# A four-block transformer-like network on eight cores: the in-order programs of the four compute engines in the second and third block are interleaved in another order

**Profile.** The page is one execution under the profiler, slowest core; times in us unless marked ns, Lnnn a source line. Parts: engine busy times, 40 slices in busy tenths (PEclk is TensorE's granted clock), DMA queues, the critical chain, the costliest instruction groups (busy, mean ns, idle before and its releaser), DMA issues.

```text
span 1087.0 us, 6199 instructions; the slowest of 8 cores (1079.9 to 1087.0 us)
## 1 busy us (share of the span) xinstructions
PE 635.3 (58%) x2072; PEld 345.6 (32%) x2072; DVE 776.9 (71%) x856; ACT 615.2 (57%) x462; POOL 236.3 (22%) x96
## 2 busy tenths in 40 slices
PE   3711111259999959571379999884326686402278
PEld 1200000144566644341136666352101334100045
DVE  4699999866499999994385844968848496842432
ACT  1762222014776525200259998689757999999401
POOL 0224444302024344340030110113103030311000
PEclk9855555567999978786569999998556688656589
DMA  8000000020122100003702228000170700000000
GB/s 258 0 0 0 0 0 0 1 78 1 39 78 78 39 1 0 1 0 86 127 19 59 78 58 97 1 1 0 58 78 0 77 1 20 1 0 0 0 1 19
DMA packets 18287, 36.76 MB, mean 34 GB/s; under 512 B 2104, under 2 KB 12864, under 8 KB 17872
## 3 DMA queue, kind: packets, MB, share of 16 engines
q1 hardware_dynamic: 18256, 36.38, 15.6%
HBM read 32.17 MB, written 4.19 MB: 33 GB/s over the span
## 4 chain that ended last, share of the span: by engine, by line
PE 22%; ACT 11%; DVE 11%; issue 4%; DMA 1%; POOL 1%; SPq 1%; DVEq 0%; ACTq 0%
PE pb L1225 5%; PE pb L1237 5%; DVE n_c L821 3%; ACT score L1061 3%; ACT score L1056 3%; PE pb L1253 3%; DVE score L807 2%; PE pb L1270 2%; ACT score L1051 2%; PE pb L1322 2%; PE pb L1263 2%; DVE score L814 1%; ACT log_m L1040 1%; ACT score L1066 1%; DMA k_stack<-qk_parts 1%
## 5 line engine op out<-in xcount | busy, mean ns | idle before, releaser
L1107 POOL TENSOR_TENSOR score<-score,log_m 128x2048 f32<-128x2048 f32 x16 | 72.8, 4547 | 387.1 <-ACT score L1042 387.1
L974 ACT ACTIVATE decay<-delta_dx,neg_a 128x511 f32<-128x511 f32 x128 | 81.7, 709 | 129.9 <-DVE state L610 127.4
L610 DVE TENSOR_TENSOR_SCAN state<-decay,state 128x2048 f32<-128x2048 f32 x32 | 142.0, 4439 | 0.8
L97 ACT ACT_TABLE_LOAD x65 | 83.4, 1283 | 76.6 <-PEq L399 74.8
L1237 PE MATMUL pb<-w,h 128*128 128x256 f32 x512 | 114.9, 379 | 0.0
L1225 PE MATMUL pb<-mt,w 128*128 128x512 f32 x256 | 114.8, 596 | 0.0
L821 DVE TENSOR_REDUCE n_c<-score 128x4 f32<-128x2048 f32 x32 | 72.1, 2277 | 46.7 <-ACT score L1066 46.7
L1094 POOL TENSOR_TENSOR y<-y,state 128x1024 f32<-128x1024 f32 x30 | 71.0, 2366 | 151.6 <-DVE state L610 151.6
L1237 PEld LDWEIGHTS pb<-w,h 128*128 128x128 f32 x512 | 97.2, 190 | 19.8 <-issue 5.9
L1322 PE MATMUL pb<-score,v_n 128*32 128x512 f32 x256 | 40.3, 788 | 108.1 <-DVE v_n L834 108.1
L1091 POOL TENSOR_TENSOR y<-y,state 128x1024 f32<-128x1024 f32 x30 | 70.8, 2362 | 85.5 <-DVE state L617 84.1
(11 more groups left out here) (173 smaller groups left out, 1055.5 us busy)
## 6 DMA issues: line engine op xcount, KB each, us to landing
w<-in_w SPq DMA_DIRECT2D x32, 512.0 KB, 3.6
q_stack<-qk_parts SPq DMA_DIRECT2D x32, 128.0 KB, 8.9
k_stack<-qk_parts SPq DMA_DIRECT2D x32, 128.0 KB, 9.6
qk_parts<-w_in_xa SPq DMA_DIRECT2D x1, 1536.0 KB, 5.5
qk_parts<-qk_part SPq DMA_DIRECT2D x1, 1536.0 KB, 5.5
w_in_xa<-in_x SPq DMA_DIRECT2D x2, 512.0 KB, 4.5
w_in_xa<-in_w_in SPq DMA_DIRECT2D x1, 1024.0 KB, 7.5
out<-x_res SPq DMA_DIRECT2D x2, 512.0 KB, 3.0
```

The lines of the kernel that those rows point to most:

```text
L97: self.act.preload_act_table_set(name)
L610: dve.tensor_tensor_scan(out=flat, data0=decay[:, n % 2].rearrange("p c t -> p (c t)"), data1=flat, initial=0.0, op0=ALU.mult, op1=ALU.add ...
L974: last = act.activation(decay[:, n % 2, c, 1:], delta[:, c, 1:], ACT.Exp, scale=neg_a[:, c, n:n + 1])
```

**Starting point.**

| | before |
|---|---|
| median time (lowest to highest of 3) | 1087.84 us (1086.57 to 1087.96) |
| span of the profiled execution, slowest core | 1087.0 us |
| spans of the 8 cores | 1079.9 to 1087.0 us |
| DVE (VectorE) busy | 776.9 us, 71% |
| PE (TensorE) busy | 635.3 us, 58% |
| ACT (ScalarE) busy | 615.2 us, 57% |
| POOL (GpSimd) busy | 236.3 us, 22% |

**Computes.**

```python
x = x + mamba_moe(layernorm(x))     # reads below
x = x + ffn(layernorm(x))
x = x + attention(layernorm(x))
x = x + ffn(layernorm(x))

def mamba_moe(x):                   # D=256, DI=512, 16 states, 8 experts, top 2
    h = x + mamba(ln(x))            # conv, silu, softplus, a scan over 512 tokens for 16 states
    m = ln(h)
    w = top2_weights(softmax(m @ router_w.T))
    return h + sum(w[..., e] * (silu(m @ w1[e].T + b1[e]) @ w2[e].T + b2[e]) for e in range(8))

def ffn(x):                         # int32 weights / 127, hidden 768
    return (silu(x @ wg.T) * (x @ wu.T)) @ wd.T

def attention(x):                   # 16 heads of 16
    q, k, v = heads(x @ w_qkv.T + b_qkv); q, k = l2norm(q), l2norm(k)
    cos = q @ k.T                                              # 512 x 512 for each head
    s = (1 + arccos(clip(cos, -1 + 1e-7, 1 - 1e-7))) ** -3.2
    p = s / (s.sum(-1) * s.sum(-2))  # row and column sums; then rows normalised
    return (p / p.sum(-1)) @ v @ w_out.T + b_out
```

**Modification.** Only the strings of `WEAVE` change, on all four engines in both blocks. No instruction, semaphore wait, buffer or order within a stream is changed; what changes is how the steps of the streams alternate in each engine's list. The other form of writing the strings (brackets, other line breaks, the order of the keys) means nothing.

```diff
--- before.py
+++ after.py
@@ -153,27 +153,31 @@
 
 WEAVE = {
     "second": {
-        "dve": "x1 l1 x1 l1 x1 l1 x1 l1 x1 l5 x1 l6 x10 l3 x5 l1 x1 l3 x5 l1 x1 l3 x5 l1 x1 l3 x5 l1 x1 l4 x6 l3 "
-               "x5 l1 x1 l1 x1 l1 x1 l1 x1 l1 x1 l1 x1 l6 x10 l1 x2 l2 x2 l2 x2 l1 x1 l1 x1 l1 x1 l1 x1 l2 x2 l1 "
-               "x1 l2 x3 l1 x2 l1 x3 ",
-        "act": "x1 l1 x1 l1 x1 l17 x2 l5 x1 l1 x1 l1 x1 l2 x1 l1 x1 l2 x1 l2 x1 l1 x4 l1 x2 l3 x3 ",
-        "pe": "x2 l1 x1 l7 x1 l3 x12 l2 x4 l1 x3 l1 x2 l1 x5 l1 x1 l1 x5 l1 x1 l1 x4 l1 x2 l1 x4 l1 x2 l1 x4 l1 "
-               "x1 l1 x5 l1 x2 l1 x4 l1 x2 l1 x1 l2 x2 l1 x1 l1 x4 l1 x1 l1 x5 l1 x1 l1 x3 l3 x1 l1 x2 l1 x2 l1 "
-               "x2 ",
-        "pool": "l15 x1 l1 x3 l1 ",
+        "dve": ("x1 l1 x1 l2 x1 l1 x1 l4 x1 l1 x2 l1 x1 l2 x1 l2 x1 l3 x2 l2 x3 l1 x3 l1 x2 l1 x1 l1 x1 "
+               "l1 x1 l1 x2 l1 x2 l2 x2 l1 x4 l3 x2 l1 x3 l1 x1 l1 x1 l1 x3 l2 x2 l2 x3 l1 x2 l1 x1 l1 "
+               "x1 l1 x1 l1 x2 l1 x1 l1 x2 l1 x1 l1 x4 l3 x1 l1 x1 l1 x4 l2 x2 l1 x4 l1 x1 l1 x1 l2 x1 "
+               "l1 x10 l4 "),
+        "act": ("x1 l2 x2 l18 x1 l4 x1 l1 x1 l2 x2 l3 x2 l1 x1 l3 x5 l1 x2 l1 x1 l2 x2 "),
+        "pool": ("l15 x1 l1 x3 l1 "),
+        "pe": ("x2 l7 x1 l2 x4 l2 x3 l2 x5 l1 x5 l2 x3 l1 x4 l1 x2 l1 x3 l1 x4 l1 x1 l1 x6 l1 x2 l1 x3 "
+               "l2 x6 l1 x2 l1 x3 l2 x6 l2 x4 l2 x2 l1 x1 l1 x6 l1 x2 l1 x1 l1 x4 l2 x2 l1 x3 l1 x2 l1 "),
     },
     "third": {
-        "pe": "m3 x1 m3 x1 m7 x2 m2 x1 m1 x1 m2 x1 m2 x1 m2 x3 m2 x1 m2 x1 m2 x1 m2 x1 m1 x1 m1 x52 o1 m2 o1 m1 "
-               "x1 m2 x1 m2 x1 m2 x3 m1 x1 m2 x3 m2 x1 m2 x2 m2 x4 o1 m5 x1 m2 o1 x1 m2 x1 m2 x1 m2 x1 m1 x2 o3 "
-               "m2 o1 m30 x3 m2 x12 o1 x1 m2 x1 m2 x1 m2 x1 m2 o1 m8 o1 m14 o5 x19 ",
-        "dve": "x1 m1 x1 m5 x1 m5 x1 a2 x1 m2 x1 m2 x1 m1 x1 m2 x1 m2 a2 x2 m1 x1 m1 x1 m2 x1 m4 x1 m3 x1 m1 x10 "
-               "o1 x1 o2 x2 o1 x2 o1 x1 o1 a2 x6 a2 x17 o1 m1 x1 m2 o1 x1 m2 o1 x1 m2 o1 x2 m1 x1 m1 x1 m1 o1 x1 "
-               "a2 m2 o1 x3 m2 o1 x2 m2 x1 o1 a2 x5 m5 x1 m2 o1 x1 m2 o1 x1 m2 x2 m2 x2 m2 o1 x2 m1 x1 o1 x1 o2 "
-               "a2 x1 o1 x1 a2 x2 o10 m16 a2 m9 a2 m7 o1 x6 o1 x2 o1 x2 o1 x1 o2 a2 x3 o1 x3 a2 m2 o1 m2 x2 m4 x3 "
-               "m8 o7 a2 m7 a2 m9 o8 a2 o2 a2 o8 x21 ",
-        "act": "x2 a1 x1 a4 x1 a1 x1 a3 x1 a2 x1 a3 x1 a2 x1 a3 x1 a2 x1 a3 x1 a2 x7 a5 x1 a7 x1 a19 x1 a5 x7 a34 "
-               "x8 ",
-        "pool": "a11 x4 a21 ",
+        "dve": ("x1 a1 x1 m5 x2 m2 x1 m2 x1 m2 x2 m1 x1 m1 x2 m2 a1 x2 a1 m1 x3 m1 x1 a1 m3 x2 m1 x2 m1 "
+               "x4 m1 x1 m1 x3 m1 x1 m1 x3 o1 a1 o1 m1 x3 m1 x1 m1 a1 o1 m1 x1 o1 x1 m1 x1 m1 x2 o2 a1 "
+               "x4 a1 x10 o1 m2 x1 m1 o1 x1 o1 m1 x1 m1 x2 m1 x1 m1 x1 o1 m2 x1 m1 x3 o1 m2 x2 a1 x1 a2 "
+               "m1 o2 m3 o1 x4 m1 x1 a1 x1 o1 m2 x1 m1 x1 m2 x2 m2 x4 m1 x1 m2 x1 o1 m3 x1 m1 a1 m1 x1 "
+               "a1 o2 a1 o1 x1 a1 o4 m2 o1 m7 a1 m2 o1 m5 o1 a1 o4 a2 m1 o1 m4 o1 x2 m9 a1 o1 m1 x1 o1 "
+               "m1 a1 o2 a2 o1 a1 o1 m1 x1 m2 x2 m1 x1 m1 o1 m3 o2 m6 a1 m2 a1 o1 x1 o1 a1 o2 x1 o1 x1 "
+               "m2 o1 m7 o2 m2 a1 m2 x1 m1 a2 m2 x1 a1 x1 o4 x1 o3 x3 o1 x1 o5 x3 o2 x22 "),
+        "act": ("x3 a2 x1 a1 x1 a5 x2 a4 x1 a3 x1 a1 x1 a2 x1 a3 x2 a2 x3 a1 x1 a1 x2 a3 x1 a6 x1 a27 x1 "
+               "a2 x1 a1 x1 a6 x1 a2 x1 a6 x1 a2 x1 a8 x1 a8 x8 "),
+        "pool": ("a11 x3 a1 x1 a20 "),
+        "pe": ("m2 x1 m3 x1 m2 x1 m2 x2 m2 x1 m1 x1 m1 x2 m2 x2 m1 x4 m1 x3 m1 x1 m1 x2 m1 x1 m1 x3 m2 "
+               "x4 m2 x1 m1 x5 m1 x8 m1 x1 m1 x1 m1 x3 m1 x2 m1 x18 m2 o1 x1 m2 o1 x3 m1 x1 m2 x3 m1 x1 "
+               "m2 x1 m1 x1 m1 x2 m2 x2 m1 x1 m1 x1 o1 m3 x2 m2 x1 m1 x1 m2 x1 m1 o1 m4 x1 m2 x1 m1 o1 "
+               "m2 o1 m15 o1 m4 o1 x1 m1 x1 m12 o1 m1 x1 m2 x2 m4 x1 m1 o1 m1 x1 m1 x1 m4 o1 m5 x2 o1 m2 "
+               "x1 m9 x1 o1 x3 o1 x4 o2 x19 "),
     },
 }
 
```

**Effect.** New time over old: 0.9638, so faster.

| | before | after |
|---|---|---|
| median time | 1087.31 us (4 runs, 1086.57 to 1087.96) | 1047.31 us (4 runs, 1046.82 to 1056.13) |
| ratio, 95% interval | | 0.9638 (0.9581 to 0.9695) |
| span of the profiled execution, slowest core | 1087.0 us | 1045.0 us |
| spans of the 8 cores | 1079.9 to 1087.0 us | 1039.1 to 1045.0 us |
| DVE / PE / ACT busy | 776.9 / 635.3 / 615.2 us | 756.2 / 641.3 / 601.5 us |

The kernel became 3.6% faster, 40 us, where 12 were forecast. The mean clock granted to TensorE was 0.76 to 0.77 of full speed in both.

What follows compares the result with a forecast made beforehand. The prediction took every engine's work as unchanged, so that only idle time on the path could change. Its terms summed as 1087.8 - 5 - 8 = about 1075 us, 8 times in 10 between 1048 and 1103.

Steps and rivals of the forecast that it cites:

- The work on every engine stays what it was, only idle time can go: Whole kernel: every engine's work is unchanged, so the time can change only through idle time on the path.
- The transfer at the end of the second block hides the last weighing, gating and hand-over: Second block's end: an estimated 11 us of sequence 1's last operations run beside the transfer; 5 us saved.
- Nothing else is won in the second block: Second block ahead of its end: the prediction's sum has no gain from there, only 5 us from the end.
- The third block's experts are bound by TensorE: Third block: TensorE sets the experts' pace at 13.8 us each; later ScalarE sets it at 47.1 us a group.
- The feared rival: Third block: strewn cosine steps wait for clippings, delaying experts and ScalarE by 21 us; 1104 us; slower overall given 0.32.
- 21 us of ScalarE's work are put off behind the experts: Third block: 18 attention steps instead of 24 before the eighth expert's silu; six activations of 3.5 us put off.
- Group 4's wait is covered by more steps, 8 of 23.1 us saved: Third block: 14 instead of 10 steps before group 4 cover most of 16.4 us and part of 6.7; 8 saved.
- The tail stays: Third block's end: the stretch behind the last group stays as it was, no change in time.

**Why the prediction was right on the direction and wrong on the size.**

The main cause of the outcome: in both blocks the steps that everything waits for now stand behind fewer steps of the other streams, on all the engines in the way at once. That took the kernel from 1087.3 to 1047.3 us. The second block gives 18.8 us of it; that was measured by putting its new lists into a kernel that otherwise stayed the same (1085.5 to 1066.7 us). The third gives about 23 by the trace. A kernel with only the new order around the q, k, v chain also had 16 of them up to group 4, but kept only 3.8 us at the end, so that the rest of the third block's lists keeps what the chain wins is shown by the whole change alone.

- **The work on every engine stays what it was, only idle time can go: wrong.** ScalarE loads 55 tables instead of 65, 12.8 us less work, and two VectorE instructions on the path are no longer held up by GpSimd, 7.9 us. Both follow from the order. One of the ten loads stood inside VectorE's wait of 10.4 us in the second block's opening, and one went from groups 4 to 7, where ScalarE sets the pace. What the other eight were worth is open, as no kernel changed the loads alone.
- **The transfer at the end of the second block hides the last weighing, gating and hand-over: forecast 5 us. Right.** With the end of that block alone in the new order the kernel took 0.9958 (0.9927 to 0.9989) of the time, 4.6 us, and from the last scan to the spill it was 26.3 us instead of 32.2.
- **Nothing else is won in the second block: wrong, and 12 us missing.** The forecast read only its end, and the block was called near full on VectorE, though the busy tenths of its first two whole slices are 6 and 4. In the opening the old order had VectorE standing 10.4 us for the second half of the softplus correction, behind two experts' silus on ScalarE, and 4.0 us for the first projection. In all cores' median the first scan now comes at 287.8 us instead of 300.1. Two runs show that this is no property of one list. With only ScalarE's silus moved, the first scan gained 1.6 us, within the scatter, since TensorE had its row broadcast behind the first down products. With the opening changed on VectorE, ScalarE and TensorE it gained 12.3 us, but the last scan only 3 to 5 on the cores at the usual clock (1.5 in the median of all): VectorE's wait for the experts' down products rose from 3.3 to 11.5 us. With the whole block in the new order both scans came 12 us earlier. There each mix from the second expert's on stands one or two states later.
- **The third block's experts are bound by TensorE: right.** From the block's start to the last expert's down products it is 141.8 us before (531.2 to 673.0) and 139.6 after (509.1 to 648.7), though the cosine steps (32 of them, not the 34 that were counted) are strewn among them. The feared rival, that each of those would wait for its clipping, did not come.
- **21 us of ScalarE's work are put off behind the experts: wrong.** The step counted as 24 in the old list was the next norm, not the eighth silu, which stands behind 21 attention steps. So three steps are put off and not six, about 10.5 us. In the same stretch ScalarE's work is 124.7 us before and 111.0 after, six instructions fewer: these three, and three table loads (18 before, 15 after).
- **Group 4's wait is covered by more steps, 8 of 23.1 us saved: right in kind, mis-sized, and with a term missing.** ScalarE reaches group 4 20.8 us earlier after the block's start (288.9 to 268.1), and the waits of 16.4 and 6.7 us are gone. The missing term is the q, k, v chain itself, which the forecast put at nothing. With only the order around that chain changed, the time from the block's start to its spill fell from 250.5 to 235.6 us; the new kernel has 231.0. In the old order VectorE was busy for 54.75 of the 59.40 us between the last down product of the first FFN and the spill; in the new one for 36.63 of 47.30:

```profile
722.30:781.70 59.40, 23.82 (x102) 12.14 (x94) 54.75 (x68) 50.98 (x26) 13.38 (x6) 0.74 0.00 0
```

```profile
695.30:742.60 47.30, 27.93 (x104) 13.57 (x96) 36.63 (x61) 42.83 (x20) 8.69 (x5) 0.76 0.00 0
```

The first line is the stretch before, the second after, each on the slowest core: window, its length, then PE, PEld, DVE, ACT and POOL busy with counts. The 18 us less on VectorE are mostly four sums of attention scores (2.3 us each) and one difference (2.3 us) that now stand behind the chain, and two instructions that no longer meet a GpSimd one (7.9 us, below). So the chain was not held up by idle time of VectorE but by work of the other streams. ScalarE's own list had to change with it: with that list left old, the spill came 10 us later. The other 5 us of the block's front lie ahead of the chain, in the experts and the first FFN; no kernel took them apart.

- **The part around group 4 is enough for the gain: not forecast, but tried, and false.** Group 4's clippings put ahead alone made the kernel 1.0% slower, as the loads were not there yet and group 3's sums had to wait with the clippings. The whole chain in the new order gave 0.9991 of the time, since ScalarE then stood 12.0 us for a difference two steps on. With that difference moved it gave 0.9965, and ScalarE stood 11.8 us at the norm behind it. In the new kernel, where that norm stands behind group 5's first logarithm, ScalarE waits 3.9 us in all from group 4 to the end of group 7, and 16.2 in the partial one. The partial kernel loses 10 us there and the new one wins 4.6; the difference is what the rest of the lists is worth. That the moved norm is most of this is argued from the trace and was not run by itself.
- **The tail stays: right within 2 us.** It is 75.5 us instead of 73.3.

The sum of the medians is 18.6 + 19.6 + 1.3 + 4.6 - 2.2 = 41.9 us, against 42.0 between the spans. So the steps that failed are two terms that the prediction put at nothing without a reason: the second block ahead of its end, worth 12 us, and the q, k, v chain of the third block, worth 15 us up to its spill. The first could be read in the trace before, as a wait of 10.4 us. The second is no wait there: VectorE was busy for 54.75 of 59.40 us, and what could go was what it did.

**What to carry to other kernels.**

Where several in-order engines are fed from interleaved streams, the price of a new order has two parts. One is the standing time of the engine that paces each stretch: list its longest waits over the whole block, and ask of each whether the new lists put its releaser earlier on every engine in the way. The other is the work of other streams that stands inside the chain on the path, which no list of waits shows. Table loads, which the order of the steps brings about, belong to it. An early start is kept only if the lists behind it move too; three of the partial edits here just handed the wait to the next step that was placed for the old pace (10.4 us from ScalarE to TensorE, 16.4 to 12.4, 12.0 to 11.8). Count steps by expanding the lists by name, since a count off by one norm step was worth half of a term here.

**What the runs showed of the hardware.**

Two VectorE instructions were held by GpSimd ones. In the kernel before, on the slowest core, the scaling of q and k took 6.62 us, and after 2.28 (the norm floor, which bounds the squared norms from below, 3.78 and 0.22 us). The scaling took 6.6 us on all eight cores before, and 2.3 on all eight once the q, k, v chain stood in the new order. VectorE before:

```profile
753.17 3.78 DVE L778 TENSOR_SCALAR ss<-ss 128x128 f32<-128x128 f32 x1
...
761.77 6.62 DVE L784 TENSOR_TENSOR h<-h,ss 128x2048 f32<-128x2048 f32 x1
```

GpSimd before:

```profile
752.34 4.53 POOL L1107 TENSOR_TENSOR score<-score,log_m 128x2048 f32<-128x2048 f32 x1 [2.27 <-ACT score L1042]
761.54 4.69 POOL L1107 TENSOR_TENSOR score<-score,log_m 128x2048 f32<-128x2048 f32 x1 [4.68 <-ACT score L1042]
```

VectorE after:

```profile
724.43 0.22 DVE L782 TENSOR_SCALAR ss<-ss 128x128 f32<-128x128 f32 x1
...
725.76 2.28 DVE L788 TENSOR_TENSOR h<-h,ss 128x2048 f32<-128x2048 f32 x1
```

Both slow ones began just behind the start of a GpSimd difference and ended about their own time after its end: 761.54 + 4.69 = 766.23, and 2.16 us later, at 768.39, the scaling is done. The Trainium skill, page "SBUF — State Buffer", section "Who interferes with whom", says that a VectorE instruction with two SBUF inputs contends with a GpSimd one that reads SBUF, for a port pair that works as an exclusive lock, and that issue order decides who waits. The trace agrees for the scaling, whose inputs h and ss both lie in SBUF; the norm floor has a single input and was held too, 3.78 us. Here it made an order worth 7.9 us on the path: after, the same two instructions met no GpSimd one.

A change of ScalarE's table cost the 1.28 us of the load and nothing visible beside it: in the kernel before, a silu ended at 292.13 us, the load ran from 292.15 to 293.43, and the next activation began at 293.44.

A lower TensorE clock went with longer times in some stretches only. In the set where the mean granted clock was 0.72 to 0.73 instead of 0.76, with the old second block the first scan came at 300.9 us as before (300.1), and the last at 483.7 instead of 467.8; the stretch that ScalarE paces (group 4 to 7), in the kernel with the old third block, was 192.9 us, against 193.7.
